# Moving the routing work at a Mamba batch's end into the next batch's first states

### What is the reference?

```python
def step(h, inp):                       # Mamba, 16 states for each of 256 channels
    dA_t, dBx_t, C_t = inp
    h = dA_t * h + dBx_t
    y_t = jnp.einsum('bdn,bn->bd', h, C_t)
    return (h, y_t)
...
logits = x @ router_w                   # second mixture: x is the normalized output of Mamba
top_vals, top_idx = jax.lax.top_k(logits, K)                     # K = 2 of E = 8
importance = jax.nn.softmax(top_vals.astype(jnp.float32), axis=-1).astype(x.dtype)
one_hot = top_idx[..., None] == jnp.arange(E)[None, None, :]
combine = jnp.sum(jnp.where(one_hot, importance[..., None], 0.0), axis=1)
gate = jax.nn.silu(jnp.einsum('th,ehf->etf', x, w1))
up = jnp.einsum('th,ehf->etf', x, w3)
expert_out = jnp.einsum('etf,efh->eth', gate * up, w2)
out = jnp.einsum('te,eth->th', combine, expert_out)
```

### Which lines change?

Nothing is computed differently. From batch 2 on, `count`, `place`, `weigh`, `ratios` and `scatter` of batch b-2 stand in states 0 to 2 of batch b, where they were at the end of batch b-1. The counts go to the PSUM bank `tile_u`, in which the expert tiles' second product is also made, and no longer to `pp`; so `raise_` gets a wait for the placing, and turning waits for `both_ready`. In the last batch all of the routing of batch 6 stands in earlier states (`ROUTE_LAST`). On TensorE the expert pieces of a batch's state 0 are issued ahead of the turning of y.

```diff
+ROUTE = {"stats": 3, "norm": 6, "turn": 9, "turned": 12, "logits": 12, "logits_out": 15, "turn_logits": 13, "choose": 14}
+ROUTE_LAST = {"stats": 2, "norm": 5, "turn": 3, "turned": 6, "logits": 6, "logits_out": 9, "turn_logits": 7, "choose": 8,
+              "count": 10, "place": 10, "weigh": 11, "ratios": 13, "scatter": 12}
...
-        way2.begin(sems, ctx, x, XR, [pp, pp], pp, level_at=FULL_AT, full_first=True)
+        way2.begin(sems, ctx, x, XR, [pp, pp], pp, level_at=FULL_AT, full_first=True, count_bank=tile_u)
...
+        def slot(b, name):
+            return (ROUTE_LAST if b == B - 1 else ROUTE)[name]
...
 # GpSimd
-                if b >= 1:
-                    way2.scatter(pool, b - 1, 1 - par)
+                    if b >= 2 and n == 2:
+                        way2.scatter(pool, b - 2, par)
+                    if b == B - 1 and n == ROUTE_LAST["scatter"]:
+                        way2.scatter(pool, B - 2, 1 - par)
...
 # ScalarE
-                        if n == 15:
+                        if n == slot(b, "logits_out"):
                             way2.logits_out(act, b - 1)
-                            way2.ratios(act, b - 1)
+                    if b >= 2 and n == 2:
+                        way2.ratios(act, b - 2)
+                    if b == B - 1 and n == ROUTE_LAST["ratios"]:
+                        way2.ratios(act, B - 2)
...
 # VectorE
+                    if b >= 2 and n == 0:
+                        way2.place(dve, b - 2, par)
+                    if b >= 2 and n == 1:
+                        way2.weigh(dve, b - 2, par)
...
+                    if b == B - 1 and n == ROUTE_LAST["place"]:
+                        way2.place(dve, B - 2, 1 - par)
+                    if b == B - 1 and n == ROUTE_LAST["weigh"]:
+                        way2.weigh(dve, B - 2, 1 - par)
...
                     nc.vector.tensor_tensor(xb, xb, yp[:, c, :].rearrange("p (i e) -> p i e", i=QT), ALU.add).then_inc(y_added, 1)
-                if b >= 1:
-                    way2.place(dve, b - 1, 1 - par)
-                    way2.weigh(dve, b - 1, 1 - par)
...
 # TensorE
                     elif b >= 3:
-                        pe.wait_ge(way2.placed, b - 2)
+                        pe.wait_ge(way2.both_ready, b - 2)
...
             def raise_(i):
                 if i:
                     pe.wait_ge(t_hid, i)
+                if placed_by(begins(i) + 1):
+                    pe.wait_ge(way2.placed, placed_by(begins(i) + 1))
...
+            def placed_by(g):
+                counts = [tile_step(b, 0) for b in range(2, B)] + [tile_step(B - 1, ROUTE_LAST["count"])]
+                return sum(c < g for c in counts)
...
+            def count(r, g):
+                pe.wait_ge(t_hid, sum(begins(i) + 1 < g for i in range(INSIDE)))
+                way2.count(pe, r)
...
-                    if n == 0:
+                    if n == 0 and b == 0:
                         expert_step(tile_step(b, 0))
+                    if b >= 2 and n == 0:
+                        count(b - 2, tile_step(b, 0))
...
+                    if b == B - 1 and n == ROUTE_LAST["count"]:
+                        count(B - 2, tile_step(b, n))
...
                 expert_step(tile_step(b, NS - 1))
-                if b >= 1:
-                    way2.count(pe, b - 1)
                 if nxt:
                     spread_c(b + 1, 1 - par, 0)
                 add_up(b, par, NS - 1)
                 if nxt:
                     spread_b(b + 1, 1 - par, 1)
+                    expert_step(tile_step(b + 1, 0))
                 pe.wait_ge(y_ready, b + 1)
```

More of the change, by code:

```diff
@@ L804, in rows_of, with begin @@
         return QT * (r % self.depth)
-    def begin(self, sems, ctx, x, depth, turn_banks, logit_bank, xT=None, level_at=(), full_first=False):
+    def begin(self, sems, ctx, x, depth, turn_banks, logit_bank, xT=None, level_at=(), full_first=False, count_bank=None):
         nc = self.nc
@@ L818, in begin @@
         self.turn_banks, self.logit_bank = turn_banks, logit_bank
+        self.count_bank = logit_bank if count_bank is None else count_bank
         self.x, self.depth, self.level_at, self.full_first = x, depth, level_at, full_first
@@ L956, in place @@
         dve.wait_ge(self.counted, r + 1)
-        then(nc.vector.tensor_copy(self.total[:, :, :], self.logit_bank[:, 256:256 + QT * E].rearrange("p (t e) -> p e t", e=E)))
+        then(nc.vector.tensor_copy(self.total[:, :, :], self.count_bank[:, 256:256 + QT * E].rearrange("p (t e) -> p e t", e=E)))
         then(nc.vector.tensor_tensor_scan(self.run[:, :, :].rearrange(flat), self.fresh, self.total[:, :, :].rearrange(flat), 0.0,
@@ L965, in place @@
         then(nc.vector.tensor_tensor(self.run[:, :, :], self.run[:, :, :], self.total[:, :, :], ALU.subtract))
-        ins = nc.vector.tensor_tensor(self.place_[:, :, :], self.logit_bank[:, 128:128 + QT * E].rearrange("p (t e) -> p t e", e=E),
+        ins = nc.vector.tensor_tensor(self.place_[:, :, :], self.count_bank[:, 128:128 + QT * E].rearrange("p (t e) -> p t e", e=E),
                                       self.run[:, :, :].rearrange("p e t -> p t e"), ALU.add)
@@ L1161, in count @@
         b = self.both[:, :, :].rearrange("p t e -> p (t e)")
-        self.nc.tensor.matmul(self.logit_bank[:, 128:128 + QT * E], self.earlier, b, start=True, stop=True)
-        self.nc.tensor.matmul(self.logit_bank[:, 256:256 + QT * E], self.ones, b, start=True, stop=True).then_inc(self.counted, 1)
+        self.nc.tensor.matmul(self.count_bank[:, 128:128 + QT * E], self.earlier, b, start=True, stop=True)
+        self.nc.tensor.matmul(self.count_bank[:, 256:256 + QT * E], self.ones, b, start=True, stop=True).then_inc(self.counted, 1)
     def _tick(self, n):
@@ L1946, in states @@
                     if b >= 1:
-                        if n == 6:
+                        if n == slot(b, "norm"):
                             way2.inv_std(act, b - 1)
                             way2.normalize_by_act(act, b - 1, 1 - par)
-                        if n in (12, 13):
-                            way2.turned_out(act, b - 1, (n - 12,))
-                        if n == 15:
+                        if n - slot(b, "turned") in (0, 1):
+                            way2.turned_out(act, b - 1, (n - slot(b, "turned"),))
+                        if n == slot(b, "logits_out"):
                             way2.logits_out(act, b - 1)
-                            way2.ratios(act, b - 1)
+                    if b >= 2 and n == 2:
+                        way2.ratios(act, b - 2)
+                    if b == B - 1 and n == ROUTE_LAST["ratios"]:
+                        way2.ratios(act, B - 2)
             act.wait_ge(setup, 1)
@@ L2052, in states @@
                     if b >= 1:
-                        if n == 3:
+                        if n == slot(b, "stats"):
                             dve.wait_ge(y_added, HC * b)
@@ L2056, in states @@
                             way2.stats(dve, b - 1)
-                        if n == 14:
+                        if n == slot(b, "choose"):
                             way2.choose(dve, b - 1)
+                    if b == B - 1 and n == ROUTE_LAST["place"]:
+                        way2.place(dve, B - 2, 1 - par)
+                    if b == B - 1 and n == ROUTE_LAST["weigh"]:
+                        way2.weigh(dve, B - 2, 1 - par)
                 if b < 0:
@@ L2239, in states @@
                         expert_step(tile_step(b, n))
+                    if b == B - 1 and n == ROUTE_LAST["count"]:
+                        count(B - 2, tile_step(b, n))
                     between(n, b, par, nxt, more, {}, prepare)
-                    if b >= 1 and n in (9, 10):
-                        if n == 9:
+                    if b >= 1 and n - slot(b, "turn") in (0, 1):
+                        if n == slot(b, "turn"):
                             if nxt:
@@ L2245, in states @@
                             else:
-                                pe.wait_ge(way2.placed, b - 1)
-                        way2.turn(pe, b - 1, 1 - par, (n - 9,))
-                    if b >= 1 and n == 12:
+                                pe.wait_ge(way2.both_ready, b - 1)
+                        way2.turn(pe, b - 1, 1 - par, (n - slot(b, "turn"),))
+                    if b >= 1 and n == slot(b, "logits"):
                         way2.logits_by_expert(pe, b - 1)
-                    if b >= 1 and n == 13:
+                    if b >= 1 and n == slot(b, "turn_logits"):
                         way2.turn_logits(pe, b - 1)
@@ L2276, in _ @@
             schedule(pe, {}, prepare, start, states)
-            pe.wait_ge(way2.placed, B - 1)
+            pe.wait_ge(way2.both_ready, B - 1)
             way2.turn(pe, B - 1, (B - 1) % 2)
@@ L2280, in _ @@
             way2.turn_logits(pe, B - 1)
-            way2.count(pe, B - 1)
+            count(B - 1, tile_step(B, 0))
             way2.widen_tables(pe, pp, 2)
```

### Where does the old version spend its time?

How to read it: one execution, slowest core, us unless ns; L and a number is a source line. 1 busy time by engine, 2 the same in 40 slices (tenths; PEclk the granted TensorE clock), 3 DMA queues, 4 the chain that set the end, 5 groups by cost and what they waited for, 6 DMA issues and landing times. The chain is left out here.

```text
span 2368.1 us, 28621 instructions
## 1 busy us (share of the span) xinstructions
PE 1952.5 (82%) x8422; PEld 1080.2 (46%) x8423; DVE 1283.1 (54%) x2371; ACT 1034.4 (44%) x1829; POOL 748.9 (32%) x949
## 2 busy tenths in 40 slices
PE   2778888878888569778998888888788886499998
PEld 1334444444444346444544444444344443266665
DVE  4645554654654312205877777777877796222222
ACT  1143434434434222257767575757465663122222
POOL 0001110110120224324535454546344544244443
PEclk9689989989999789889999999999899998699999
DMA  4804044043140164265554545453245452552221
GB/s 141 160 2 97 26 96 90 19 109 69 41 109 11 56 224 93 45 192 168 156 161 123 158 132 156 125 155 96 92 127 152 128 173 64 168 150 44 45 43 24
DMA packets 173546, 249.62 MB, mean 105 GB/s; under 512 B 17872, under 2 KB 120592, under 8 KB 170256
## 3 DMA queue, kind: packets, MB, share of 16 engines
q1 hardware_dynamic: 142896, 203.64, 30.3%
q0 software_dynamic: 30528, 44.49, 9.4%
HBM read 188.21 MB, written 61.55 MB: 105 GB/s over the span
## 5 line engine op out<-in xcount | busy, mean ns | idle before, releaser
L2010 DVE TENSOR_TENSOR_SCAN ma_hs<-ma_dA,ma_dBx 128x1024 f32<-128x1024 f32 x128 | 305.8, 2389 | 0.0
L461 DVE TENSOR_REDUCE rowmax<-mx 128x1 f32<-128x384 f32 (+3 forms) x352 | 211.7, 638 | 150.1 <-PE mx L610 146.6
L389 ACT ACTIVATE probs<-sc 128x384 f32<-128x384 f32 (+1 forms) x384 | 184.1, 528 | 247.8 <-PE sc L641 246.0
L2170 PE MATMUL ma_yp<-ma_hC,cf 128*128 128x512 f32 x512 | 251.3, 614 | 0.0
L2020 DVE TENSOR_TENSOR ma_hC<-ma_hs,ma_bC 128x1024 f32<-128x1024 f32 x128 | 155.9, 1218 | 137.9 <-issue 137.5
L1340 DVE TENSOR_TENSOR f_hid<-f_gate,f_up_p 128x512 f32<-128x512 f32 x76 | 52.3, 688 | 303.1 <-PE f_up_p L1390 303.1
L608 PE MATMUL mx<-KS,QS 96*128 96x384 bf16 (+3 forms) x512 | 147.6, 335 | 66.2 <-DVE rowmax L461 58.5
L653 PE MATMUL O<-probs,V 128*32 128x512 f32 (+3 forms) x1024 | 162.7, 462 | 12.1 <-ACT probs L389 12.1
L1939 ACT ACTIVATE ma_dA<-ma_dt,ma_A 128x511 f32<-128x511 f32 x256 | 170.3, 715 | 0.4
L1181 POOL DMA_INDIRECT expert_rows_f<-f_xh,f_slot_now x128 | 148.7, 1162 | 41.9 <-issue 41.9
L1168 POOL TENSOR_TENSOR f_tick<-cf 128x1 f32<-128x1 f32 x36 | 8.4, 233 | 479.7 <-DVE f_xh L1000 437.9
(11 more groups left out here) (276 smaller groups left out, 3547.9 us busy)
## 6 DMA issues: line engine op xcount, KB each, us to landing
ma_tw<-in_w_dram SPq DMA_DIRECT2D x204, 512.0 KB, 3.9
f_w<-in_w_dram SPq DMA_DIRECT2D x48, 512.0 KB, 5.0
qk_parts<-parts SPq DMA_DIRECT2D x8, 1536.0 KB, 6.1
f_xin<-expert_rows_f POOLq DMA_DIRECT2D x76, 132.5 KB, 2.4
ma_txin<-expert_rows_f SPq DMA_DIRECT2D x68, 132.5 KB, 3.8
QS<-qk_parts SPq DMA_DIRECT2D x16, 384.0 KB, 8.6
KS<-qk_parts SPq DMA_DIRECT2D x16, 384.0 KB, 10.4
QS<-qk_parts SPq DMA_DIRECT2D x16, 256.0 KB, 10.9
```

What stands on the lines that cost most here:

```text
L389: nc.scalar.activation(probs[h % 4][:, c0:c1], sc[n][:, 0:c1 - c0], ACT.Exp, scale=HD ** -0.5).then_inc(exp_done, 1)
L461: nc.vector.tensor_reduce(rowmax[:, i, h:h + n], mx[u % 2][:, 0:n * (i + 1) * P].rearrange("p (h k) -> p h k", h=n), AX.X, ALU.max).then_i ...
L2010: nc.vector.tensor_tensor_scan(hs[n % 2][:, :, :].rearrange(flat), dA[n % AHEAD][:, :, :].rearrange(flat), dBx[n % 2][:, :, :].rearrange(f ...
L2170: last = nc.tensor.matmul(yp[:, c, :], ident, hC[n % 2][:, c, :], start=n == 0, stop=n == NS - 1)
```

### How fast was the old version?

| | |
|---|---|
| median of three runs | 2370.53 us |
| profiled execution, its own time / span of the trace | 2370.03 us / 2368.1 us |
| PE, DVE, ACT, POOL busy over the span | 82%, 54%, 44%, 32% |
| stretch 1310 to 1425 us (about one Mamba batch): PE, DVE, ACT busy | 102.44, 88.01, 74.81 us of 115.00; clock 0.96 |
| stretch 1996 to 2062 us (routing of the last batch alone): PE, DVE busy | 21.09, 19.48 us of 66.00; clock 0.61 |
| scan `ma_hs`, 128x1024, 128 of them | mean 2389 ns |

### What was predicted before the run?

TensorE was taken to set the pace inside a batch, losing mostly where batches meet. Six ends at 9 less about 1 us give 48, plus 3 and 4: 55 us off 2370.5, about 2316 us, range 2300 to 2338.

### What happened to the run time?

New time over old: 0.973, so faster.

The changed kernel takes 2307.68 us (median of four runs, 2304.58 to 2308.89) against 2369.88 us before in the same comparison: the ratio is 0.973, with a 95% interval of 0.9711 to 0.975. That is 62.2 us less. The profiled execution took 2308.89 us, its span is 2307.0 us.

A forecast was written before the change was run, and what follows sets the result against it.

The forecast's parts named there:

- The main cause: At batch ends from batch 1 on: ScalarE's ratio waits for VectorE's choosing and delays an expert tile's output; moving it removes this.
- 8 us for the ratio: Per batch end, batches 1 to 6: 6.99 us of VectorE standing plus about 1 us of slower matmuls behind it.
- The first term: At a batch end: VectorE, done with choosing, stands 6.99 us, counted as saved in full.
- The second: Behind VectorE's 6.99 us wait at a batch end: matmuls slowed by the fallen clock, about 1 us saved.
- 1 us per batch end for placing and weighing: Between the addition of y and next dBx: 3.58 us leave, return in states 0 and 1; only 1 us counted.
- new small waits: At each of six batch ends: about 1 us lost, taken off the 9 us gain.
- 3 us for the last batch: Last batch: it loses the ratio wait too, but routing pressed into earlier states may stall; 3 us saved.
- Behind the last batch 4 us: After the last batch: statistics begin 3.58 us earlier and the last scatter can follow; 4 us saved.

### Why was the prediction right, and which terms were off?

**The main cause.** The forecast took one wait for the thing that each batch end pays: ScalarE's wait for its input of the ratio, the exponential that turns the gap between the logits of the two chosen experts into the ratio of their weights. It was that wait. In the kernel before, ScalarE stood 9 to 12 us at a ratio of 0.2 us until VectorE had chosen; behind it in ScalarE's list was the output of an expert tile, and TensorE stood 6.4 us for that output. With nothing but the ratio moved, to state 2 of the next batch, the kernel took 2313.65 us against 2368.22, which is 54.6 us, where the whole change gave 62.2 us. With the whole change but the ratio of batches 0 to 5 left in its old place it took 2358.12 us, and its six batch ends took 50.3 us more than in the changed kernel. The Trainium skill, "TensorE: Matmul & The Clock Gate", section "Architectural detail: the array is 16× 32×32, not 1× 128×128", states that ScalarE's and VectorE's queues are strictly first in, first out. The trace agrees, with the tile's output standing those 9.21 us behind the ratio though it did not need it.

**The size of one batch end.** The forecast took 8 us for the ratio: 6.99 us that VectorE stood, and about 1 us of slower matmuls behind. With the ratio moved alone six ends gave 51.0 us, 8.5 each. The first term was sized well: that wait of VectorE, ahead of the multiplication by C, measured 6.2 to 7.0 us at the six ends, 6.8 on average, and is gone. The second was too small, and its reason was wrong. Behind the multiplication VectorE stood a second time, 2.2 to 2.7 us for the second product of an expert tile, and 0.2 to 0.3 us with the ratio moved: 2.0 us per end. Slowness of the matmuls is the smaller part of it, 0.15 us on average and 0.5 at most: VectorE stands 2.16 us there also at the end of batch 0, which has no ratio and where the gate's four matmuls take 1.88 us. The trace shows what hides it when the ratio is moved: TensorE works on while VectorE chooses, and the product is nearly done when VectorE asks for it. Of the 8.8 us of the two waits about 0.3 are lost again elsewhere.

**The clock.** After the wait of 6.4 us at the end of batch 5 the granted clock was 0.50, the level of 1.2 GHz, for the next 4.8 us, and the gate's four matmuls took 3.62 us; at 1.00, the level of 2.4 GHz, they take 1.88, as they do at that place in the changed kernel. Over the six ends TensorE's busy time fell by 12.2 us with the whole change, 2.0 us per end (14.5 us, 2.4 per end, with the ratio alone). But most of this lies inside the 6.99 us and not behind them: the spreading of C that VectorE waits for stands behind the four transposes and the gate's four matmuls, and these took 2.2 us longer at the lower clock. The section "What's actually happening" of the same page of the Trainium skill says that the clock has these two levels and falls with idleness. That agrees with the 0.50 and 1.00 of these rows.

**Placing and weighing, and the pieces.** The forecast counted 1 us per batch end for placing and weighing leaving the stretch behind the addition of y, helped by the gate that fills TensorE's wait for y, and then took 1 us off again for new small waits: together nothing. That balance held nearly: the six ends took 648.62 us with the whole change and 651.29 with the ratio alone, 0.4 us per end. The reason given for the gain was wrong, though, so that this term came out near is partly luck. The expert pieces ahead of turning y measured 0.9 us when added to the ratio and nothing when taken from the whole change (2307.16 against 2307.68 us). Nor does the placing gain: from the start of `ma_yT`, VectorE's first operation behind the last state, at the end of batch 5 to the making of dBx for state 3 it takes 1751.96 - 1733.93 = 18.0 us in the changed kernel and 1750.52 - 1732.72 = 17.8 with the ratio moved alone. VectorE works there almost without a gap, so what is moved into states 0 and 1 is paid there. What the rest of the change does gain at a batch end is mostly the counting, which the forecast did not name: its matmuls no longer stand on TensorE ahead of the last addition to y. VectorE's wait for that addition, ahead of `ma_yT`, is 2.43 us at five of the six ends in every kernel with the counting in its old place and 2.06 or 2.07 in every one with it moved (2.2 and 1.8 at the sixth), 2.2 us over the six ends.

**The last batch and behind it.** The forecast was 3 us for the last batch, 2.5 were measured, and 2.3 of them come with the ratio alone: pressing the routing into earlier states neither stalled nor gained. The ratio gives less here than at the other ends because no gate's matmuls stand between the turning of the tile and the spreading of C: VectorE stood 2.35 us and not 7. Behind the last batch 4 us were forecast and 4.3 measured, from 373.08 to 368.82 us. The ratio alone left that stretch at 372.8 us, so those 4 us come from the early placing, weighing and scattering of batch 6. By the traces about 3.1 us of them come from VectorE, whose statistics of the last batch no longer stand behind 3.58 us of placing and weighing, and about 1.0 us from GpSimd, which is free when the last scatter can begin; no run parted the two.

**The sum.** 48 + 3 + 4 = 55 us was forecast; the trace has 53.6 + 2.5 + 4.3 = 60.4 us. What was missing is almost all in the six batch ends, 8.9 us each and not 8: chiefly VectorE's second wait, 1 us more than the term that stood for it, and the counting.

### What carries over to other kernels?

Look for a small instruction that waits for another engine and stands ahead of work that a third engine needs: its price is not its 0.2 us but the wait handed on, here 8.5 us at each of six ends, and it is saved by moving the instruction to where its input is long ready. Follow the wait to the engine that sets the pace and add up all of that engine's waits behind it, here 6.8 and 2.0 us. What the matmuls behind a wait of TensorE lose at the lower clock may already lie inside the wait that is read there, and is then not added again. Moving work on the engine that sets the pace of a stretch, or filling another engine's wait in that stretch, only renames the wait.

### What did the runs show of the hardware?

The clock's share of a wait was large: behind 6.4 us of idleness the next four transposes took 1.09 us and not 0.60, and the gate 3.62 us and not 1.88, 2.2 us in all. Over six batch ends TensorE was busy 12.2 us less when 41.4 us of its idle time were gone.

The scan of 1024 columns, 2.28 us as a rule, takes 4.3 us four times in the kernel before and six times in the changed one. In all ten cases it begins 0.15 to 0.24 us behind the start of one of GpSimd's additions of the same size, and the next of them, which begins while the scan runs, takes 4.2 us and not 2.36. The scans sum to 310.0 us after the change and to 305.8 before. Timelines of VectorE and of GpSimd in the changed kernel:

```profile
1703.56 4.29 DVE L2023 TENSOR_TENSOR_SCAN ma_hs<-ma_dA,ma_dBx 128x1024 f32<-128x1024 f32 x1
```

```profile
1703.34 2.36 POOL L1751 TENSOR_TENSOR ma_mag<-ma_mag,ma_ez 128x1024 f32<-128x1024 f32 x1
1705.77 4.23 POOL L1753 TENSOR_TENSOR ma_dt<-ma_mag,ma_pos 128x1024 f32<-128x1024 f32 x1
```

The ends of these rows fit taking turns: the scan ends at 1707.85 us, 2.15 us behind the end of the first addition (1705.70), and the second addition ends at 1710.00, 2.15 us behind the end of the scan. The Trainium skill, "GPSIMD Engine Reference", section "8. Key points", says that GpSimd shares its SBUF interfaces with VectorE and contends with instructions that have two SBUF inputs. The trace agrees in that this scan, which has two, is long in these overlaps; no run here took GpSimd's additions away to show it.
